# Four stages of two transformer layers, run half by half of the batches, with the seams of one half placed inside the loop of the other

## What was changed

The loops stay, but every item of a seam is done for one half of the batches, and stands in a table by the step of a loop after which it is done. The tables name the items for all engines; each engine walks through its own part of them. The first half's seam after the first attention lies in the second half of that attention's loop, the second half's in the loop of the first experts, and so on. Beside this, the normalisation moves from VectorE to GpSimd (with a power of -0.5 for the root), half of the routing exponentials become powers on GpSimd, the second attention keeps two score buffers in place of three and sums its heads in one GpSimd addition in place of two, GpSimd weights 8 of 16 heads in place of 4, and the output projection of the second attention is one product in place of four. The core of the diff:

```diff
-POOL_HEADS = 4
+POOL_HEADS = 8
+AUX0 = {-1: [("piece", p) for p in range(4)], 5: [("turn", A0B)], 9: [("values", 0)], 13: [("values", 1)],
+        17: [("gather", 0)], 18: [("gather", 1)], 21: [("turn", P0A)], 23: [("wp", 0)], 25: [("first", 1)],
+        26: [("turn", F0A)], 27: [("logit", 0)], 30: [("wt", 0)]}
...
+AUX_F0 = {0: [("gather", 2)], 1: [("gather", 3)], 4: [("turn", P0B)], 5: [("wp", 1)], 8: [("turn", F0B)],
+          10: [("logit", 1)], 11: [("piece1", 0)], 12: [("piece1", 1)], 13: [("piece1", 2)], 14: [("wt", 1)],
+          15: [("piece1", 3)], 16: [("piece1", 4)], 17: [("piece1", 5)], 18: [("sum0", 0)], 19: [("piece1", 6)],
+          20: [("piece1", 7)], 21: [("values1", 0)], 22: [("turn", A1A)], 23: [("values1", 1)],
+          24: [("piece1", 8)], 25: [("piece1", 9)], 26: [("piece1", 10)], 27: [("piece1", 11)]}
+AUX_A1 = {-1: [("sum0", 1)], 0: [("turn", A1B)], 1: [("piece1", 12), ("piece1", 13)],
+          2: [("piece1", 14), ("piece1", 15)], 11: [("turn", F1A)], 12: [("logit", 2)], 15: [("wt", 2)]}
+for _b in range(B):
+    AUX_A1[2 * _b + 3] = AUX_A1.get(2 * _b + 3, []) + [("wo", _b)]
+AUX_F1 = {4: [("turn", F1B)], 7: [("logit", 3)], 14: [("wt", 3)], 33: [("sum1", 0)], SUBS1: [("sum1", 1)]}
...
         @block.gpsimd
+            def norm(i, src):
+
+                pool.wait_ge(ln["var"], i + 1)
+                pool.tensor_tensor(rstd[:, half_of(i)], rvar[:, half_of(i)], minus_half[:], ALU.pow).then_inc(ln["std"], 1)
+                pool.wait_ge(ln["std"], i + 1)
+                normalised(pool, i, src)
...
+                if u == 4:
+                    norm(P0B, attn_bf)
+                if u == 8:
+                    norm(F0B, resid)
+                if u == 12:
+                    exponential(1)
...
-                pool.tensor_tensor(hsum[:, u % 2], hprobs[:, u % 3, 0:H // 2, :], hprobs[:, u % 3, H // 2:H, :],
-                                   ALU.add).then_inc(s["pairs"], 1)
-                pool.wait_ge(s["pairs"], u + 1)
-                pool.tensor_tensor(hsum[:, u % 2, 0:H // 4, :], hsum[:, u % 2, 0:H // 4, :],
-                                   hsum[:, u % 2, H // 4:H // 2, :], ALU.add).then_inc(s["fours"], 1)
+                pool.tensor_tensor(hsum[:, u % 2], hprobs[u % 3][:, 0:H // 2, :], hprobs[u % 3][:, H // 2:H, :],
+                                   ALU.add).then_inc(a1["pairs"], 1)
...
         @block.vector
+                for item in AUX_F0.get(u - 1, []):
+                    kind, k = item
+                    if kind == "turn" and k == F0B:
+                        tokens_low(k)
+                    elif kind == "turn" and k == A1A:
+                        tokens_low(k, aux_bank(item))
+                    elif kind == "piece1":
+                        stack1(k, aux_bank(item))
...
+                dve.tensor_reduce(hsum1[:], ps[:, 6, 0:2 * UQ].rearrange("p (n q) -> p q n", n=2), AX_X,
+                                  ALU.add).then_inc(a1["tot"], 1)
...
         @block.tensor
+                for item in AUX_F0.get(u, []):
+                    kind, k = item
+                    bank = free(item)
+                    if kind == "gather":
+                        gather_heads(k, bank)
...
+                    elif kind == "piece1":
+                        project1(k, bank)
...
+            def project_out(b, bank):
+                pe.wait_ge(a1["ot"], b + 1)
+                mm(ps[:, bank, 0:D], heads1[:, b % 2, :], wo1).then_inc(a1["wo"], 1)
```

More of the change, by code:

```diff
@@ L79 @@
 W_WO = _at + 2
[L80 to L86, removed]
+W_END = W_WO + D
+R_GATE, R_RB = 0, H
+R_END = R_RB + HB * E0
+SUPER = HALVES * G
+STEPS = SUPER * HB
+A0A, A0B, P0A, F0A, P0B, F0B, A1A, A1B, F1A, F1B = range(10)
+NORM_HALF = (0, 1, 0, 0, 1, 1, 0, 1, 0, 1)
+TO_F = (A0A, A0B, P0A, F0A, P0B, F0B, F1A, F1B)
+TO_HI = (A0A, A0B, F0A, F0B, A1A, A1B, F1A, F1B)
@@ new lines @@
+PIECES1 = [(what, half, g) for what, half in (("k", 0), ("k", 1), ("q", 0), ("q", 1)) for g in range(G)]
+Q1 = 2 * G
+AUX0 = {-1: [("piece", p) for p in range(4)], 5: [("turn", A0B)], 9: [("values", 0)], 13: [("values", 1)],
+        17: [("gather", 0)], 18: [("gather", 1)], 21: [("turn", P0A)], 23: [("wp", 0)], 25: [("first", 1)],
+        26: [("turn", F0A)], 27: [("logit", 0)], 30: [("wt", 0)]}
+for _sg in range(1, SUPER):
+    for _kind, _n in enumerate((HB * _sg - 6, HB * _sg - 5, HB * _sg - 4)):
+        if _sg > 1 or _kind:
+            AUX0[max(_n, 0)] = [("piece", 3 * _sg + _kind)] + AUX0.get(max(_n, 0), [])
@@ L235, in sync, with aux_freed, normalised @@
                 self.eng.wait_ge(self.counter, self.n)
-        block = ctx.enter_context(nc.Block())
[L242 to L270, removed]
+        def aux_freed(item):
+            kind, k = item
+            if kind == "turn":
+                if k in (A1A, A1B):
+                    return ln["xl"], to_hi(k)
+                return (ln["xf"], to_f(k)) if k in (P0A, P0B) else (ln["xh"], to_hi(k))
+            return {"piece": (a0["stk"], k + 1), "values": (a0["vcopy"], k + 3), "gather": (a0["heads"], k + 1),
+                    "first": (a0["firstb"], k + 1), "wp": (a0["res"], k + 1), "logit": (route["lmax"], k + 1),
+                    "wt": (route["wtc"], k + 1), "piece1": (a1["stk"], k + 1), "values1": (a1["vcopy"], k + 1),
+                    "sum0": (ffn[0]["res"], k + 1), "sum1": (ffn[1]["res"], k + 1),
+                    "wo": (a1["res"], k + 1)}[kind]
+        def normalised(eng, i, src):
+            for b in range(half_of(i).start, half_of(i).stop):
+                eng.tensor_scalar(xn[:, b, :], src[:, b, :], mv[:, b, 0:1], rstd[:, b:b + 1], ALU.subtract,
+                                  ALU.mult).then_inc(ln["norm"], 1)
+        block = ctx.enter_context(nc.Block())
         def gate_up0(sp, u):
@@ L333, in _ @@
                 if u + 5 < U0:
-                    sp.wait_ge(s["wlo"], u + 2)
+                    sp.wait_ge(ffn[0]["wlo"], u + 2)
                     gate_up0(sp, u + 5)
-                if u + 3 < U0:
-                    sp.wait_ge(s["gw"], u + 1)
-                    weight_row(sp, 0, u + 3, 3)
[L339 to L348, removed]
+                if u + 2 < U0:
+                    sp.wait_ge(ffn[0]["down"], u + 1)
+                    down0_w(sp, u + 2)
+                if u + 3 < U0 and not E0 - 3 <= u < E0:
+                    sp.wait_ge(ffn[0]["gw"], u + 1)
+                    weight_row(sp, 0, u + 3, 3)
+                if u == E0 - 1:
+                    route_out(sp, 0, 1)
+                    for r in range(E0, E0 + 3):
+                        sp.wait_ge(ffn[0]["gw"], r - 2)
+                        weight_row(sp, 0, r, 3)
+                if u == U0 - 3:
+                    sp.wait_ge(ready["rezeroed"], 4)
+                    sp.wait_ge(a1["stk"], Q1 + G)
+                    for j in range(GH):
+                        rows_j = slice(SLOT * j, SLOT * (j + 1))
+                        sp.dma_start(q_blk[rows_j, :, j, :].bitcast(F32),
+                                     q_st[rows_j, :, :].bitcast(F32)).then_inc(a1["blk0"], 16)
+            sp.wait_ge(ffn[0]["wlo"], U0)
+            for v in range(2):
+                gate_up1(sp, v)
+            sp.wait_ge(ffn[0]["down"], U0)
+            for v in range(2):
+                down1_w(sp, v)
+            for b in range(HB, B):
+                if b == HB:
+                    sp.wait_ge(a1["stk"], Q1 + 2 * G)
+                sp.wait_ge(a1["st"], 2 * (b - HB) + 2)
+                cols = slice((b - HB) * P, (b - HB + 1) * P)
                 for j in range(GH):
@@ L663, in _ @@
+                if b >= 2:
+                    act.wait_ge(a1["wo"], b - 1)
+                copy(heads1[:, b % 2, :], ps[:, 7, (b % 2) * P:(b % 2 + 1) * P]).then_inc(a1["ot"], 1)
             exponentials(0)
-            for n in range(3 * G + 2, 4 * G):
-                round_piece(s, n, bank1(n))
             exponentials(1)
@@ new lines, in statistics, with tokens_low, add_half @@
+            def statistics(src, batches):
+                for b in batches:
+                    chain.step(dve.bn_stats(stats[:, b, :], src[:, b, :]))
+            def tokens_low(i, bank=None):
+                cols = cols_of(i)
+                dve.wait_ge(ln["xh"], to_hi(i))
+                src = x_f[:, cols] if bank is None else ps[:, bank, :]
+                dve.tensor_tensor(x_lo[:, cols], src, x_hi[:, cols].bitcast(F32), ALU.subtract).then_inc(ln["xl"], 1)
+            def add_half(done, half, bank, out_sem):
+                dve.wait_ge(done, half + 1)
+                tiles = resid[:, half * HB:(half + 1) * HB, :]
+                dve.tensor_tensor(tiles, tiles, ps[:, bank, :].rearrange("p (b d) -> p b d", b=HB),
+                                  ALU.add).then_inc(out_sem, 1)
@@ new lines, in route_max, with route_scores @@
+            def route_max(r, bank):
+                e = (E0, E1)[r // 2]
+                dve.wait_ge(route["logit"], r + 1)
```

(180 more changed lines are left out.)

1231 lines of the change are left out of this document (604 added, 627 removed).

## The computation

```python
x = x + xattn0(layernorm(x), ctx)    # 16 heads of 8; keys and values from ctx and x, 256 per query;
                                     # key 0 has a fixed weight tanh(gate), softmax over the others;
                                     # out = layernorm(round_to_bf16(out)) * ln_g + ln_b; out @ Wp.T + bp
x = x + ffn0(layernorm(x))           # 16 experts of 128, top 4 by softmax, gate and up clipped, biases
x = x + xattn1(layernorm(x), ctx)    # 16 heads; softmax over the HEADS (axis 1), not over the keys
x = x + ffn1(layernorm(x))           # a base expert and 8 routed ones of 352, top 2, renormalised
return x
```

## Where the time went without the edit

| what | us |
| --- | --- |
| median of three runs | 454.64 |
| the profiled execution | 459.1 |
| its span | 457.2 |
| TensorE (PE) busy in the span | 399.7 |
| VectorE (DVE) busy | 336.2 |
| ScalarE (ACT) busy | 248.7 |
| GpSimd (POOL) busy | 247.6 |
| mean granted clock of TensorE | 0.934 of full |

### One profiled run, no edit

One profiled execution on the slowest core, in us unless ns is written; L12 is line 12 of the kernel. 1 busy time (PEld: TensorE's weight loads), 2 busy tenths in 40 slices (PEclk: granted clock), 3 DMA queues, 4 the chain that ended last, 5 costly groups with the idle time before them and its releaser, 6 DMA issues.

```text
span 457.2 us, 7597 instructions
## 1 busy us (share of the span) xinstructions
PE 399.7 (87%) x2674; PEld 300.0 (66%) x2674; DVE 336.2 (74%) x567; ACT 248.7 (54%) x428; POOL 247.6 (54%) x223
## 2 busy tenths in 40 slices
PE   0689999999859699999868789997696999999995
PEld 0557777776547566666445578876575777777773
DVE  5596766665374367777866789883695899999995
ACT  3347666455336266777627434343473676767761
POOL 9233333234311258999700299995233677767773
PEclk9999999999975799999988899997597999999999
DMA  8310101000000556667303024000103533434321
GB/s 294 97 29 24 25 24 25 24 24 3 0 13 0 131 163 213 203 192 205 120 0 71 0 66 125 3 4 1 32 28 123 126 111 130 140 120 141 107 100 49
DMA packets 29446, 37.57 MB, mean 82 GB/s; under 512 B 3553, under 2 KB 19169, under 8 KB 29410
## 3 DMA queue, kind: packets, MB, share of 16 engines
q1 hardware_dynamic: 29410, 37.11, 27.0%
HBM read 32.51 MB, written 0.66 MB: 73 GB/s over the span
## 4 chain that ended last, share of the span: by engine, by line
PE 29%; POOL 11%; DVE 4%; ACT 2%; issue 2%; DMA 2%; POOLq 0%; SPq 0%; ACTq 0%
PE ps L1051 28%; POOL room L435 4%; POOL room L438 4%; POOL room L447 3%; DMA exp_f<-experts_dram 1%; PE ps L1062 1%; ACT rnd L489 1%; DVE k_st L945 1%; DVE q_blk L1015 1%; DVE stats L860 0%; POOL x_f L470 0%; DMA route<-wt_sb 0%; DVE q_st L945 0%; DVE x_lo L967 0%; POOLq L87 0%
## 5 line engine op out<-in xcount | busy, mean ns | idle before, releaser
L1051 PE MATMUL ps<-x_hi,exp_hi 128*128 128x512 f32 (+1 forms) x172 | 83.4, 485 | 0.1
L1015 DVE TENSOR_TENSOR q_blk<-room,q_blk 128x512 fp32r<-128x512 f32 (+1 forms) x54 | 65.9, 1220 | 7.8 <-ACT q_blk L489 6.4
L1051 PE MATMUL ps<-x_lo,exp_hi 128*128 128x512 f32 (+1 forms) x172 | 70.4, 409 | 0.0
L1051 PE MATMUL ps<-x_hi,exp_lo 128*128 128x512 f32 (+1 forms) x172 | 70.3, 409 | 0.0
L405 POOL TENSOR_TENSOR shift<-cst,neg_max 128x512 fp32r<-128x512 f32 x32 | 33.3, 1041 | 66.4 <-DVE neg_max L805 66.4
L453 POOL TENSOR_TENSOR exp_lo<-exp_f,exp_hi 128x704 fp32r<-128x704 f32 x18 | 30.8, 1710 | 49.8 <-ACT exp_hi L489 49.8
L544 ACT ACTIVATE room<-ps 128x512 f32<-128x512 f32 x64 | 34.8, 595 | 33.4 <-PE ps L1051 33.2
L1051 PE MATMUL ps<-q_blk 128*128 128x512 f32 (+1 forms) x162 | 47.3, 402 | 3.8 <-DVE q_blk L1015 3.8
L689 ACT ACTIVATE room<-ps 128x512 f32<-128x512 f32 (+1 forms) x54 | 32.1, 595 | 32.0 <-PE ps L1051 32.0
L805 DVE TENSOR_REDUCE neg_max<-ps 128x2 f32<-128x510 f32 x64 | 40.9, 680 | 5.7 <-PE ps L1051 5.4
L424 POOL TENSOR_SCALAR room<-room 128x512 f32<-128x512 f32 x32 | 27.6, 862 | 29.1 <-ACT room L615 20.2
(11 more groups left out here) (160 smaller groups left out, 850.5 us busy)
## 6 DMA issues: line engine op xcount, KB each, us to landing
room<-route SPq DMA_DIRECT2D x48, 256.0 KB, 3.7
exp_f<-experts_dram SPq DMA_DIRECT2D x18, 352.0 KB, 4.3
exp_f<-experts_dram SPq DMA_DIRECT2D x32, 128.0 KB, 2.6
exp_d<-experts_dram SPq DMA_DIRECT2D x18, 192.0 KB, 3.9
q_blk<-q_st SPq DMA_DIRECT2D x48, 64.0 KB, 2.0
exp_d<-experts_dram SPq DMA_DIRECT2D x32, 64.0 KB, 2.4
room<-qk_w_dram SPq DMA_DIRECT2D x2, 512.0 KB, 6.3
q_blk<-q_st SPq DMA_DIRECT2D x4, 192.0 KB, 3.5
```

The costliest lines, as they stand in the source:

```text
L1015: dve.tensor_tensor(act_lo[0:m, n % 4, :], act_f[0:m, n % 4, :], act_hi[0:m, n % 4, :].bitcast(F32), ALU.subtract).then_inc(s["alo"], 1)
L1051: return pe.matmul(dst, lhs, rhs, start=start, stop=stop, skip_group_check=True)
```

## Forecast, written ahead of the run

The prediction took the three seams between four stages, not any engine, to bound the kernel where the change acts. It summed 102 + 93 + 55 + 120 + 31 = 401 us and predicted 402, range 388 to 422.

## On the chip

Run time went up by 7.1%.

The changed kernel takes 487.09 us (median of four runs, 485.43 to 488.46) against 455.08 us for the kernel before on the same chip: a ratio of 1.071, 95% interval 1.066 to 1.076. It is 32 us slower, where 53 us less were forecast.

What follows compares the result with a forecast made beforehand.

Steps and rivals of the forecast that it cites:

- each of the others: Forecast terms besides first experts and second attention: first attention 102 us, second experts 120, start and end 31.
- three seams of 101 us: Stretches from 117 to 152, 228 to 263 and 317 to 348 us between the four stages, to be removed.
- The first experts, 93 us forecast: First experts' loop, 76 us before: filling brings VectorE to 77 and every engine close; in-order waits give 93.
- some 22 us of filling: First experts' loop: about 22 us of seam work on VectorE, the twelve projections above all, raising it from 55 to 77.
- The second attention, 55 us forecast: Second attention's loop, 54 us before and held by GpSimd at 50.2 us busy: forecast at 55 us.
- GpSimd's savings: Second attention: halved reduction and larger weighting share, with one output product for four, about make up for its filling.
- The first attention (102 forecast: First attention's loop, 93 us with TensorE busy 91.5: fillers cost in full, with some waits about 9 us, giving 102.
- the second experts (120: Second experts' loop, 99 us with TensorE and VectorE full: 7 chunks from the third seam add 15, filling 6, giving 120.
- The other side: Loops give back all 101 us and a little more through stalls and longer steps: about 462 us; slower had chance 0.05.
- stalls of TensorE through whole chains: In the loops, each filler stalls in-order TensorE for its chain through VectorE, GpSimd and ScalarE; part of the 462 us case.
- fewer score buffers: Two score buffers for three lengthen the loops' steps, as do powers on GpSimd; part of the 462 us case.

## Review

### Why the prediction was wrong

The forecast was 402 us with a range of 388 to 422; the kernel took 487.09, slower than before by a ratio of 1.071. The main cause of the slowdown is the work that the change put on GpSimd. With the routing exponentials back on ScalarE, the normalising back on VectorE (its root issued a step earlier in six places) and 4 of 16 heads weighted on GpSimd, the same interleaved kernel took 454.9 us, a ratio of 1.000 (0.996 to 1.004) to the kernel before: all 32 us of loss. The exponentials alone gave 13 us, the normalising alone 21.

That explains why the kernel got slower, and 32 of the 85 us between forecast and measurement. The other 53 us are the gain that did not come. By the stretches of that relieved kernel they lie in two terms of the forecast's sum: the first experts stood 14.5 us above theirs and the second attention 40, while each of the others came out within 2 us.

**What bounds the kernel.** The forecast said that three seams of 101 us bind it and that no engine is near full in them. That holds. But for the two middle loops it took "no engine full" to mean that the work of a seam is cheap there. The items of a seam wait for one another across engines, and in the traces they still do so inside a loop: with all projections left out, a unit of the first experts with a transposition took 4.0 us and the one with the routing weights' round trip through memory 8.5, against 2.3 for a plain unit.

**The first experts, 93 us forecast, 124 measured.** This term was reached by adding busy time: some 22 us of filling on VectorE into 76 us with room. The step that failed first is that the filling on GpSimd had no price. VectorE's busy time in the stage rose by 13 us, GpSimd's by 23 (57.9 to 80.5). Normalising a batch takes GpSimd 0.91 us against 0.27 on VectorE, and the power for 64 logits 11.0 us; the profile of the kernel before had no row for either on GpSimd, and the sum had no term for them. GpSimd clips each unit, so what stands ahead of the clip stops VectorE, ScalarE and TensorE too: in the trace TensorE stood 7.8 us behind the power. Relieved of it, the stage took 107.5 us. The projections, which the forecast named as the heaviest filling, were not the trouble: leaving out all 12 took only 5.5 us off. The loop's units then still took 101.2 us together against 72.8 in the kernel before; these 28 us go by the unit lengths to items that cross engines and are waited for within the same unit or the next. That split was read from the trace; no run took those items out one by one.

**The second attention, 55 us forecast, 94 measured.** This is the largest miss. The forecast held that GpSimd's savings about make up for its filling, and in that it was right: GpSimd's busy time in the loop was 53.8 us against 50.2 before. But the loop took 71 us, and two things stood in the sum at nothing. The first is an entrance of 23 us, a seam that was not removed: the query blocks' DMA leaves only after the experts' last unit (TensorE waits 7.5 us), then the scores, the second half's sum and its norm follow one after the other, at a granted clock of 0.71. The second is the waiting in steps that hold items, 17 us in all: most of them take 4.5 to 8 us where a plain one takes 3.4. With GpSimd relieved the stage still took 95 us, entrance included. Leaving out the four projections then took 10 us off, some 2.5 each, part of it through a granted clock of 0.92 in place of 0.84.

**The first attention (102 forecast, 112 measured) and the second experts (120, 126).** Here the sums came out: with GpSimd relieved the two took 103 and 120.5 us. The missing 9 and 5 us were GpSimd's prices again.

**The DMA round trips.** They cost little beside this: sending the routing weights earlier and the query blocks group by group gave 6 us with GpSimd loaded and 4.5 with it relieved, to 450.4 us. Waits of 3.7 and 4.8 us were left.

**The other side.** The forecast named stalls of TensorE through whole chains, fewer score buffers and powers on GpSimd as the way to a slower kernel, at 462 us, but gave slower 0.05. The stalls and the powers came, and the powers alone were worth 13 us. The buffers did not: plain steps of the second attention took 3.4 us on average before and after. Normalising on GpSimd, the largest single price with 21 us, stands on neither side of the forecast. What became of the 101 us is this: 23 us of seam are left, and the four loops grew from 322 to 432 us together. How much each item of a seam costs in a loop was not taken apart by a run, but for the projections, which are 14 us.

### What to carry to other kernels

Work taken out of a seam and spread over a loop is cheap only where no engine has to wait for it in its own order. Here 12 projections spread over one loop cost 0.46 us each, less than TensorE's own time for them; four of the same, packed into the first steps of another loop, cost some 2.5 each; and items that cross several engines and are needed a step later bring their chain along. Before moving an operation to another engine, measure it there once: an operation that has no row on that engine in any profile has no known price, and the forecast needs a wide range for it. And where every engine is below full in a stage, look for the chain, not for room.

### What the runs showed of the hardware

The power on GpSimd took 11.02 us for 64 elements per partition and 5.45 for 32, so here it goes by the element; the power of -0.5 for 4 took 1.03. ScalarE's exponential of the same 64 took 0.26 us and 1.28 us for each table load.

The Trainium skill, GPSIMD Engine Reference, section Engine selection, sends elementwise work to VectorE and calls an operation with one input roughly line-rate on GpSimd. The normalising multiplication here has one input besides two values per partition and took GpSimd 0.91 us against VectorE's 0.27, so for it the measurement decides. It is not the number of elements that costs: GpSimd's clip between two constants, with four times the elements (512 per partition), took 0.61 us at the least and 0.77 on average. No run shows what makes the difference.

Weighting 4 heads (256 elements per partition) took GpSimd 0.95 us on average in the kernel before. There 11 of 16 began 0.54 to 0.57 us after VectorE's share had ended and took 0.72 us; the five that overlapped it took 1.44 to 1.50. In the relieved kernel all 16 overlap, at 1.49 us on average, and most start 0.05 us behind VectorE:

```profile
258.97 0.96 DVE L1146 TENSOR_TENSOR room<-room,hrec 128x768 f32<-128x768 f32 x1
259.02 1.50 POOL L556 TENSOR_TENSOR room<-room,hrec 128x256 f32<-128x256 f32 x1 [2.00 <-DVE hrec L1143]
```

Whenever they overlap, GpSimd's instruction for 4 heads ends 0.58 to 0.60 us after VectorE's, in all 21 cases of the two kernels. Of the 0.72 us that it takes alone, then, most is done only after VectorE's product is over. In the changed kernel, with 8 heads, it ends 1.12 to 1.14 us after VectorE's where they overlap and takes 1.26 us alone. The Trainium skill, GPSIMD Engine Reference, section Specifications, says that the two engines share their interfaces to SBUF and contend when VectorE reads two inputs from it; the trace agrees with that, with 1.50 us beside VectorE and 0.72 us in the kernel before, where it began after VectorE's share had ended (281.54 us, against 279.97 and 1.00 us).
